# Gather from bf16 parts by quarters, and a combination by five groups of slots, in a two-layer mixture-of-experts kernel

**Profile.** One profiled execution on the slowest core, in us unless ns is written; L12 is line 12 of the kernel. 1 busy time (PEld: TensorE's weight loads), 2 busy tenths in 40 slices (PEclk: granted clock), 3 DMA queues, 4 the chain that ended last, 5 costly groups with the idle time before them and its releaser, 6 DMA issues.

```text
span 195.9 us, 4384 instructions
## 1 busy us (share of the span) xinstructions
PE 184.0 (94%) x1570; PEld 147.0 (75%) x1570; DVE 119.3 (61%) x369; ACT 109.0 (56%) x286; POOL 67.8 (35%) x134
## 2 busy tenths in 40 slices
PE   8999899899999989999999997799999999999995
PEld 2566667587888967577776974577999878899874
DVE  4388355889975691629689998950525998111231
ACT  4397473667536628754875134456799540576620
POOL 6379201527406961105575652081230001700000
PEclk9999999999999999999999999999999999999999
DMA  5999200000000000000000000000000000100001
GB/s 166 326 434 432 124 3 0 3 3 2 0 3 0 0 3 0 2 3 2 0 3 0 0 0 3 2 3 0 0 2 3 0 3 13 40 3 0 0 3 54
DMA packets 3478, 8.04 MB, mean 41 GB/s; under 512 B 513, under 2 KB 2689, under 8 KB 3202
## 3 DMA queue, kind: packets, MB, share of 16 engines
q1 hardware_dynamic: 3024, 7.37, 10.2%
q10 hardware_dynamic: 434, 0.39, 0.6%
HBM read 7.24 MB, written 0.52 MB: 40 GB/s over the span
## 4 chain that ended last, share of the span: by engine, by line
PE 75%; DVE 13%; ACT 5%; issue 4%; POOL 1%; ACTq 0%; DVEq 0%; POOLq 0%
PE ps L1072 10%; PE ps L1094 8%; PE ps L1166 6%; PE ps L1155 6%; PE ps L1186 5%; PE ps L895 4%; PE ps L1007 4%; PE ps L1131 4%; PE ps L983 4%; PE ps L994 3%; ACT probs L476 3%; PE ps L959 3%; DVE hid L750 2%; PE ps L918 2%; DVE nm L681 2%
## 5 line engine op out<-in xcount | busy, mean ns | idle before, releaser
L387 POOL TENSOR_TENSOR hid<-hid,wb_sb 128x256 f32<-128x256 f32 x32 | 22.5, 728 | 26.1 <-ACT wb_sb L520 25.8
L681 DVE TENSOR_REDUCE nm<-ps 128x16 f32<-128x1024 f32 x16 | 18.8, 1218 | 9.3 <-PE ps L962 8.5
L476 ACT ACTIVATE probs<-ps 128x512 f32<-128x512 f32 x32 | 17.1, 601 | 10.4 <-PE ps L994 10.4
L1072 PE MATMUL ps<-xnT,wg_sb 128*128 128x256 f32 x72 | 21.8, 393 | 0.3 <-ACT probs L476 0.2
L549 ACT ACTIVATE wg_sb<-ps,cols_sb 128x130 f32<-128x130 f32 x64 | 18.1, 376 | 5.9 <-PE ps L1166 3.8
L377 POOL TENSOR_TENSOR hid<-hid,score 128x1040 f32<-128x1040 f32 x4 | 9.5, 2391 | 31.1 <-DVE hid L817 31.1
L444 ACT ACTIVATE xn<-xs,shift,rstd 128x128 f32<-128x128 f32 x32 | 13.9, 488 | 11.0 <-POOL shift L357 11.0
L513 ACT ACTIVATE sg<-ps 128x256 f32<-128x256 f32 (+1 forms) x36 | 13.4, 381 | 11.4 <-PE ps L1072 10.5
L1072 PE MATMUL ps<-xnT,wu_sb 128*128 128x256 f32 x64 | 19.0, 379 | 0.0
L1094 PE MATMUL ps<-wd_sb,hid 128*128 128x128 f32 x144 | 18.5, 278 | 0.0
L1094 PEld LDWEIGHTS ps<-wd_sb,hid 128*128 128x128 f32 x144 | 17.5, 191 | 0.7 <-POOL hid L387 0.2
(11 more groups left out here) (141 smaller groups left out, 354.7 us busy)
## 6 DMA issues: line engine op xcount, KB each, us to landing
w_sb<-in_w SPq DMA_DIRECT2D x2, 2048.0 KB, 12.7
wg_sb<-in_wg SPq DMA_DIRECT2D x1, 576.0 KB, 6.0
xs<-in_x SPq DMA_DIRECT2D x4, 128.0 KB, 4.3
wu_sb<-in_wu SPq DMA_DIRECT2D x1, 512.0 KB, 6.8
wd_sb<-in_wd SPq DMA_DIRECT2D x1, 512.0 KB, 7.1
out_x<-xb SPq DMA_DIRECT2D x8, 64.0 KB, 1.6
wT_sb<-in_wT ACTq DMA_DIRECT2D x2, 128.0 KB, 3.7
wT_sb<-in_wT SPq DMA_DIRECT2D x1, 256.0 KB, 5.1
```

The costliest lines, as they stand in the source:

```text
L387: pool.tensor_tensor(h, h, wb_sb[:, m % NG0, :], ALU.mult).then_inc(hid0_ready, 1)
L476: act.activation(probs[n % 2][:, 2 * r:2 * r + 2, :], ps[:, bank, :].rearrange("p (j s) -> p j s", j=2), ACT.Exp, scale=ISQ).then_inc(prob ...
L681: dve.tensor_reduce(nm[n % 2][:, qt, :, 0:HG], src, AX.X, ALU.max, negate=True).then_inc(max_ready, 1)
L1072: ins = pe.matmul(ps[:, bank, k * S:(k + 1) * S], w[:, e, :].rearrange("d e i -> d (e i)"), xnT[b][:], start=True, stop=True)
```

**Timings so far.**

| what | before |
|---|---|
| median of 3 runs | 197.86 us (197.14 to 198.13) |
| profiled execution, its own time | 197.79 us |
| span of the profiled execution | 195.9 us |
| TensorE busy | 184.0 us, 94% |
| VectorE busy | 119.3 us, 61% |
| ScalarE busy | 109.0 us, 56% |
| GpSimd busy | 67.8 us, 35% |
| granted TensorE clock, all of the 40 slices | 9 tenths or more |
| chain that ended last, by engine | PE 75%, DVE 13%, ACT 5%, issue 4% |

**Computes.**

```python
def _L1_ffn_ref(x, router_w, w1, b1, w2, b2):
    capacity = max(1, int(Sz * CAP_FACTOR / E) + 1)            # 65
    scores = jax.nn.softmax(jnp.einsum('bsd,ed->bse', x, router_w), axis=-1)
    scores_t = jnp.swapaxes(scores, 1, 2)
    gate_vals, sel_idx = jax.lax.top_k(scores_t, capacity)
    tokens = x[b_idx, sel_idx]
    h = jnp.einsum('becd,edh->bech', tokens, w1) + b1[None, :, None, :]
    h = jax.nn.gelu(h, approximate=False)
    y = jnp.einsum('bech,ehd->becd', h, w2) + b2[None, :, None, :]
    gated = y * gate_vals[..., None]
    return jnp.zeros_like(x).at[b_idx, sel_idx].add(gated)

x = x + _L0_xcond_ref(_layernorm(x, axis=-1), ...)
x = x + _L0_ffn_ref(_layernorm(x, axis=-1), ...)
x = x + _L1_xcond_ref(_layernorm(x, axis=-1), ...)
x = x + _L1_ffn_ref(_layernorm(x, axis=-1), ...)
```

**Patch.** The rows that the gather reads are split into three bf16 parts whose sum is the fp32 row (`part_cast` on ScalarE, `part_less` on GpSimd), and the one-hot matrix is bf16. The gather runs by quarters of a half (four experts of one batch), each with six bf16 products in one bank, and each quarter has its own one-hot step and copy. The first round of the selection reads the transposed scores from PSUM; the copy of them is gone. The combination runs group by group: `turn_gated`, `turn_y`, the copies of `y` and `scatter` each treat one of the five groups of slots for both batches of the half, and the sums of the two batches lie in two banks. The last group's `y` is copied on ScalarE. The finish and the store treat a whole batch (128 KB) instead of half of one. The lists of all engines have a new order: the attention of the first block now runs for all four batches before the first feed-forward, the fill at the start has 9 products instead of 17, and the fills ahead of both combinations are gone (38 fill products in all before, 23 after). The diff is cut; the lists of the other engines follow the one shown.

```diff
-        onehot, gated = ([free0[h][:, i * W1H:(i + 1) * W1H].rearrange("p (q b e c) -> p q b e c", q=QT, b=BH, e=E1)
-                          for h in range(NH)] for i in range(2))
+        gated = [free0[h][:, 0:W1H].rearrange("p (q b e c) -> p q b e c", q=QT, b=BH, e=E1) for h in range(NH)]
+        onehot = [free0[h][:, W1H:W1H + W1H // 2].bitcast(BF16).rearrange("p (q b e c) -> p q b e c", q=QT, b=BH, e=E1)
+                  for h in range(NH)]
+        XP0 = W1H + W1H // 2
+        xp, xp_rest = [], []
+        for b in range(B):
+            at = XP0 + (b % BH) * 5 * QT * D // 2
+            flat = free0[b // BH][:, at:at + 3 * QT * D // 2].bitcast(BF16)
+            xp.append(flat.rearrange("p (i q d) -> p i q d", i=3, q=QT))
+            flat = free0[b // BH][:, at + 3 * QT * D // 2:at + 5 * QT * D // 2]
+            xp_rest.append(flat.rearrange("p (q d) -> p q d", q=QT))
         xsel = sb("xsel", [P, E1, BH, CAP])
...
+        def scattered(f, m):
+            return (scatter_done, (NM - 1) * f + m + 1) if m < NM - 1 else (batch_done, BH * (f + 1))
+        def y_turned(f, m):
+            return (y_ready, (NM - 1) * f + m + 1) if m < NM - 1 else (y_last, f + 1)
...
-            for n in range(NH * TH):
-                sp.wait_ge(out_ready, n + 1)
-                b, q = divmod(n, QT)
-                sp.dma_start(out_batch[b, :, q, :], xb[b][:, q, :]).then_inc(stored, 16)
-            sp.wait_ge(stored, 16 * NH * TH)
+            for b in range(B):
+                sp.wait_ge(out_ready, b + 1)
+                sp.dma_start(out_batch[b], xb[b][:].rearrange("p q d -> p (q d)")).then_inc(stored, 16)
+            sp.wait_ge(stored, 16 * B)
...
+            def part_less(b, i):
+                pool.wait_ge(xp_cast[b], i + 1)
+                pool.tensor_tensor(xp[b][:, 2] if i else xp_rest[b], xp_rest[b] if i else xn[b][:], xp[b][:, i],
+                                   ALU.subtract).then_inc(xp_less[b], 1)
...
-            def xsel_copy(f, bl, *banks):
+            def part_cast(b, i):
+                if i:
+                    act.wait_ge(xp_less[b], 1)
+                else:
+                    act.wait_ge(xn_ready[b], QT * 4)
+                    act.wait_ge(down0_done, BH * (b // BH + 1))
+                act.activation(xp[b][:, i], xp_rest[b] if i else xn[b][:], ACT.Copy).then_inc(xp_cast[b], 1)
+            def xsel_copy(f, k, bl, bank):
                 if f:
-                    act.wait_ge(up1_done, E1 * f)
-                for k in range(2):
-                    act.wait_ge(gather_done, 2 * (BH * f + bl) + k + 1)
-                    src = ps[:, banks[k], 0:4 * CAP].rearrange("p (e c) -> p e c", e=4)
-                    ins = act.activation(xsel[:, 4 * k:4 * k + 4, bl, :], src, ACT.Copy)
-                ins.then_inc(xsel_ready, 1)
-            def gatedT_copy(f, n, bank):
-                act.wait_ge(gatedT_done, 5 * f + n + 1)
-                act.activation(gatedT[:, 4 * n:4 * n + 4, :], ps[0:MS, bank, :].rearrange("m (i s) -> m i s", i=4),
+                    act.wait_ge(up1_done, E1 * f - E1 // 2 * (1 - k))
+                act.wait_ge(gather_done, 2 * BH * f + BH * k + bl + 1)
+                src = ps[:, bank, 0:4 * CAP].rearrange("p (e c) -> p e c", e=4)
+                act.activation(xsel[:, 4 * k:4 * k + 4, bl, :], src, ACT.Copy).then_inc(xsel_ready, 1)
+            def gatedT_copy(f, m, bank):
+                act.wait_ge(gatedT_done, NM * f + m + 1)
+                if f:
+                    act.wait_ge(*scattered(f - 1, m))
+                act.activation(gatedT[:, m], ps[0:MS, bank, :].rearrange("k (t s) -> k t s", t=TH),
                                ACT.Copy).then_inc(gatedT_ready, 1)
+            def y_copy_last(f, bank):
+                act.wait_ge(yTT_done, NM * (f + 1))
+                if f:
+                    act.wait_ge(*scattered(f - 1, NM - 1))
+                act.activation(y[:, NM - 1], ps[0:MS, bank, 0:BH * D].rearrange("k (b d) -> k b d", b=BH),
+                               ACT.Copy).then_inc(y_last, 1)
...
-            def choose_start(f, bank):
+            def choose_first(f, bank):
                 dve.wait_ge(scoreT_done, f + 1)
-                if f:
-                    dve.wait_ge(slotT_done, f)
-                dve.tensor_copy(sT.rearrange("r (p q) -> r q p", q=QT),
-                                ps[0:BH * E1, bank, 0:S].rearrange("r (q p) -> r q p", q=QT)).then_inc(sT_ready, 1)
+                sT = ps[0:BH * E1, bank, 0:S].rearrange("r (q p) -> r p q", q=QT)
+                link(dve.max(m8[:], sT))
+                dve.match_replace(work.rearrange("r (p q) -> r p q", q=QT), m8[:], sT, -1.0).then_inc(sT_ready, 1)
             def choose_round(f, r):
-                if r == 0:
+                if r == 1:
                     dve.wait_ge(sT_ready, f + 1)
-                cur = work if r else sT
-                link(dve.max(m8[:], cur))
-                link(dve.match_replace(work, m8[:], cur, -1.0))
+                link(dve.max(m8[:], work))
+                link(dve.match_replace(work, m8[:], work, -1.0))
...
-            def make_onehot(f, bl):
+            def make_onehot(f, k, bl):
                 dve.wait_ge(slotT_ready, f + 1)
-                if f + bl == 0:
+                if f + k + bl == 0:
                     dve.wait_ge(ld_slots, 16)
-                dve.tensor_tensor(onehot[f][:, :, bl], iota_slot[:, None, None, :].broadcast_to([P, QT, E1, CAP]),
-                                  slotT[:, :, bl][:, :, :, None].broadcast_to([P, QT, E1, CAP]),
+                e = slice(4 * k, 4 * k + 4)
+                dve.tensor_tensor(onehot[f][:, :, bl, e], iota_slot[:, None, None, :].broadcast_to([P, QT, 4, CAP]),
+                                  slotT[:, :, bl, e][:, :, :, None].broadcast_to([P, QT, 4, CAP]),
                                   ALU.is_equal).then_inc(onehot_ready, 1)
             def y_bias(f, e, bank):
                 dve.wait_ge(down1_done, E1 * f + e + 1)
                 if f and e == 0:
-                    dve.wait_ge(yTT_done, 2 * f)
+                    dve.wait_ge(yTT_done, NM * f)
                 src = ps[:, bank, 0:BH * CAP].rearrange("p (b c) -> p b c", b=BH)
                 dve.tensor_scalar(yT[:, :, e, :], src, cols_sb[:, C_B2 + e:C_B2 + e + 1], None,
                                   ALU.add).then_inc(yT_ready, 1)
-            def y_copy(f, u, bank):
-                n = (8, 2)[u]
-                dve.wait_ge(yTT_done, 2 * f + u + 1)
-                if f and u == 0:
-                    dve.wait_ge(scatter_done, TH * f)
-                src = ps[0:MS, bank:bank + 2 - u, :].rearrange("m n (i d) -> m (n i) d", d=D)[:, 0:n, :]
-                dve.tensor_copy(y[:, 8 * u:8 * u + n, :], src).then_inc(y_ready, 1)
-            def finish(f, t, bank):
-                b, q = BH * f + t // QT, t % QT
-                dve.wait_ge(scatter_done, TH * f + t + 1)
-                dve.tensor_tensor(xb[b][:, q, :], ps[:, bank, 0:D], xs[b][:, q, :], ALU.add).then_inc(out_ready, 1)
+            def y_copy(f, m, bank):
+                dve.wait_ge(yTT_done, NM * f + m + 1)
+                if f:
+                    dve.wait_ge(*scattered(f - 1, m))
+                dve.tensor_copy(y[:, m], ps[0:MS, bank, 0:BH * D].rearrange("k (b d) -> k b d", b=BH)).then_inc(y_ready, 1)
+            def finish(f, bl, bank):
+                b = BH * f + bl
+                dve.wait_ge(batch_done, b + 1)
+                dve.tensor_tensor(xb[b][:], ps[:, bank, 0:S].rearrange("p (q d) -> p q d", q=QT), xs[b][:],
+                                  ALU.add).then_inc(out_ready, 1)
...
-            def gather(f, bl, *banks):
-                claim(banks, xsel_ready, BH * f + bl + 1)
-                pe.wait_ge(onehot_ready, BH * f + bl + 1)
-                for k in range(2):
+            def gather(f, k, bl, bank):
+                b = BH * f + bl
+                n = 2 * BH * f + BH * k + bl + 1
+                claim([bank], xsel_ready, n)
+                pe.wait_ge(onehot_ready, n)
+                pe.wait_ge(xp_less[b], 2)
+                for i in range(3):
                     for qt in range(QT):
-                        ins = pe.matmul(ps[:, banks[k], 0:4 * CAP], xn[BH * f + bl][:, qt, :],
+                        ins = pe.matmul(ps[:, bank, 0:4 * CAP], xp[b][:, i, qt, :],
                                         onehot[f][:, qt, bl, 4 * k:4 * k + 4].rearrange("p e c -> p (e c)"),
-                                        start=(qt == 0), stop=(qt == QT - 1))
-                    ins.then_inc(gather_done, 1)
-            def turn_gated(f, n, bank):
-                claim([bank], gatedT_ready, 5 * f + n + 1)
-                pe.wait_ge(gated_ready, BH * f + min(BH, (4 * n + 3) // (QT * NM) + 1))
-                if f:
-                    pe.wait_ge(scatter_done, TH * f)
-                for i in range(4 * n, 4 * n + 4):
-                    t, m = divmod(i, NM)
```

(145 more changed lines are left out.)

230 lines of the change are left out of this document (85 added, 145 removed).

**Effect.** Run time went down by 3.0%.

The changed kernel takes 191.72 us (median of 4 runs, one of them at 195.51 us) against 197.53 us for the kernel before; the ratio is 0.970, with a 95% interval of 0.9662 to 0.9738. The profiled execution took 191.78 us, with a span of 189.9 us (before: 195.9 us). Beside the later experiments the changed kernel took 191.47 to 191.59 us and the ratio was 0.9683 (0.9657 to 0.9708).

What follows compares the result with a forecast made beforehand. The prediction took TensorE, busy 94% of the span, as the bound. Savings of 2.0 (gather), 1.0 (end), 2.0 (middle) and 0.4 us (start) sum to 5.4 us, giving 192.5 us, range 189.0 to 196.8.

Steps and rivals of the forecast that it cites:

- TensorE sets the time where the change acts: Whole span: TensorE is busy 94% of it, so its work or its waits set the time where the change acts.
- The gather gives back 2.0 us, and the splits are off the chain: Both gathers: 24 bf16 products at about 2.6 us a half replace fp32's 3.51 and 3.75 us; row splitting expected off the chain.
- The end saves 1.0 us: Last combination: 1.3 us of waiting for copies of y goes, a finish twice as wide adds 0.3 us.
- The middle saves 2.0 us by smaller copies, a shorter sort and quarters: Ahead of the second gather: VectorE's selection chain holds it back; these changes let TensorE follow more closely, about 2.0 us saved.
- The start gives 0.4 us, since loads and VectorE bind there: Start: nine fills instead of 17 (6.72 us) allow an earlier start, but loads and VectorE bind; 0.4 us counted.
- The way to slower: with fewer fills TensorE works slowly through the next 10 us: After the first fills: TensorE may run at 1.84 times the cost, 8.4 us, giving 200.9 us; chance of slower 0.10.

**Why the prediction was right, and where its steps missed.**

The time forecast, 192.5 us, lay 0.8 us above the 191.7 us measured. The main cause of the gain is the combination by groups: with the groups undone and the same work the kernel takes 195.13 us, 3.6 us more than the changed kernel, out of 6 us that the whole change brings. About 0.3 us of that is the order of the kernel with the groups undone at its end: from the second gather to the last combining product it took 24.42 us, the kernel before 24.13 us and the changed kernel 22.27 us. The shorter fill at the start brings 1.7 us by the chain of waits (193.43 us with 17 products, 1.9 us by the times) and the bf16 gather 0.8 us net (192.35 us in fp32, at full granted clock). These three make 6.1 us, so what was not isolated nets to about nothing if the parts add up, which no run shows: the shorter sort and the one-hot quarters on one side, the wider finish on the other.

- *TensorE sets the time where the change acts.* This held at the end, where the turns and combining products now run without a wait. In the middle VectorE's selection still ends the chain ahead of the second gather (156.05 to 160.13 us), with one copy of y of 0.42 us in it instead of 1.56 us.
- *The gather gives back 2.0 us, and the splits are off the chain.* The first half of this step was nearly right: a half fell from 3.75 to 2.85 us in the second gather and from 3.51 us to an estimated 2.67 us in the first (18 bf16 products took 2.00 us, so 24 take 2.67), 1.74 us in all. The second half failed. The splits are eight casts of 0.40 to 0.44 us on ScalarE and eight subtractions on GpSimd. Those of the first half take about 0.6 us ahead of the first gather, and behind it, with those of the second half, the chain ran through ScalarE for 5.5 us (139.1 to 144.6 us), with casts among its work; in fp32 the same stretch stood on TensorE. ScalarE was busy for 9.9 of the 10 us from 140 to 150 us, in fp32 for 9.2 us. Net the gather gave 0.8 us. The Trainium skill, in "ScalarE: Activation LUTs", section "What ACT_TABLE_LOAD costs", gives 186 ns + 0.833 ns an element for an ACTIVATE with immediate scale and bias, an estimate of 399 ns for these casts of 256 elements; the trace shows 412 and 432 ns on the mean.
- *The end saves 1.0 us.* Right in sum and wrong in its parts: 1.86 us came from the waits where 1.3 us were counted, and 0.77 us went to the finish and the store of a whole batch, where 0.3 us were counted. The new finish adds two operations of 0.42 us behind the last product, one after the other, instead of one of 0.29 us.
- *The middle saves 2.0 us by smaller copies, a shorter sort and quarters.* From the start of the first gather to the end of the second the chain lost 3.84 us (38.23 to 34.39 us). With the gather in fp32 the stretch took 35.76 us and with the groups undone 35.87 us, so 1.37 us of it are the gather's net saving and 1.48 us the groups'; about 1.0 us is left for the shorter sort and the quarters, which were not tried apart. Without the gather that is 2.5 us, so this term was 0.5 us too low. Middle and end were priced at 3.0 us together; undoing the groups alone costs 3.6 us, in part because they also fill a wait of 1.28 us for the last gelus.
- *The start gives 0.4 us, since loads and VectorE bind there.* This step failed: the eight products that were left out delay everything when put back, 1.78 us at the first scores of the attention and 1.68 us at the last combining product. What bound the start was the fill itself. With nine products the loads are close behind: in two executions of the kernel with the fp32 gather, whose start is the same, TensorE waited 0.20 and 0.76 us for a weight transfer behind the fill. The new order of the attention stages adds nothing to that as far as was measured: old order and old fill together cost 0.8 us, with an fp32 gather in both kernels, less than the 1.7 us of the fill alone.
- *The way to slower: with fewer fills TensorE works slowly through the next 10 us.* This came true in part of the executions: five of twelve of the changed kernel took 195.3 to 195.5 us. In the one of them with a trace the products behind the fill were slow, and it cost 3.5 us rather than 8.4 us. The rate was nearly right, 1.70 times against 1.84, but the slow stretch held 5.28 us of work (8.96 us long) and not 10 us.

So the sum was close by luck: two terms missed in opposite ways, the gather 1.2 us too high, the start 1.3 us too low. Most of what is left is the 0.5 us of the middle.

**What to carry to other kernels.**

When a product waits for a copy that waits for the whole of a stage, cut the stage into groups along the summed dimension: all but the last copy leave the chain, and the early groups become work for TensorE's other waits. A cheaper product that needs preparation on other engines must be priced where that preparation lands; here 1.74 us of products became 0.8 us, as half of the casts fell in a stretch where ScalarE was full. Fill products at the start are work as well: see by a run with fewer of them whether they or the loads bind, and by many executions of it whether TensorE still comes to speed each time.

**What the runs showed of the hardware.**

After a wait, TensorE can run at half its speed for some microseconds. In an execution of the kernel with the gather in fp32 that took 194.42 us it was busy for 1.24 of the 2 us from 6 to 8 us (0.76 us went to a wait for a weight transfer), and the granted clock then fell. Busy time by stretch of that kernel (us, PE, PEld, DVE, ACT, POOL, granted clock, DMA share, GB/s):

```profile
6.00:8.00 2.00, 1.24 (x9) 1.04 (x9) 1.42 (x9) 1.19 (x3) 0.86 (x5) 0.94 0.91 311
8.00:10.00 2.00, 2.00 (x8) 1.73 (x8) 1.86 (x8) 1.22 (x3) 1.76 (x5) 0.50 0.99 389
10.00:12.00 2.00, 2.00 (x12) 1.79 (x11) 2.00 (x6) 1.12 (x3) 1.68 (x6) 0.70 1.17 455
```

The wait in its chain, behind the transfer of the weights (L980 projects the values):

```profile
2.21 4.64 DMA wT_sb<-in_wT
6.85 0.14 issue
6.99 1.33 PE ps L980 x8
```

A clock of 0.50 is 1.2 GHz instead of 2.4 GHz. The kernel with the old order of the front and the splits shows the same at 98 to 102 us (0.50, then 0.67), behind a wait of 1.7 us. Not every wait does it: in the changed kernel TensorE was busy for 1.32 of the 2 us from 18 to 20 us, and the clock stayed at 1.00.

The second thing does not show in the clock column. In an execution of the changed kernel that took 195.29 us, the products behind the nine fills took up to twice their time. Its chain of waits, 0 to 60 us (L957 and L951 spread rows over the partitions, L988 projects the values):

```profile
0.97 4.02 PE ps L944 x9
5.00 1.15 PE ps L957 x2
6.14 1.71 PE ps L951 x2
7.85 2.00 PE ps L988 x8
```

and of the execution that took 191.78 us:

```profile
5.00 0.93 PE ps L957 x2
5.92 0.86 PE ps L951 x2
6.78 1.09 PE ps L988 x8
```

The chain is 3.68 us behind when the first scores begin (14.61 against 10.93 us) and the span is 193.4 us against 189.9 us. From the end of the nine fills to the next fill product it took 8.96 us (5.00 to 13.96) instead of 5.28 us (5.00 to 10.28), with TensorE busy all the time. The granted clock reads 1.00 in every stretch of both. The Trainium skill, in "TensorE: Matmul & The Clock Gate", section "Part 1: The HAM clock gate (the "warmup" mystery)", says that the slow level is the default which activity releases, and that the clock events of a trace have been seen to be unreliable; these rows fit both, though only the lengths of the products, and no clock column, show the slow stretch.

The nine fills go with it. Of the 34 executions measured with nine fills, 8 took 3.7 to 4.0 us more than the other executions of their kernel at full clock; of the 38 with seventeen fills, the kernel before among them, none did. Only the one above has a trace, so that the other seven have the same cause is not shown. Over all twelve executions of the changed kernel the mean is 193.17 us, against 193.38 us for the four with seventeen fills put back, in the other set: the shorter fill is faster when TensorE has come to speed behind it and slower when it has not, and on the mean it brings little here.
